# Stacked rows four partitions apart, and projections moved to slots 0 and 1 of a step

## The diff under test

The stacked rows of one part lie four partitions apart, with the 16 rows of both halves of the heads interleaved in one copy. A copy takes one block of heads (`o`), writes 32 partitions of 4 KB each, and has the weights' rows in an order to match; the number of stacking copies of a batch stays 12. Each block of four slots has its own semaphore. The rows between are zeroed, the products take 63 and 64 rows, and a small copy of zeros clears the rows of the maxima for each batch. The next batch (stage N) is transposed in slot 7; queries are projected in slot 0, keys in slot 1, and the uses of the PSUM banks and the work of ScalarE and VectorE follow. The load of batch a+2 and the first half's maxima are now issued behind all stacking copies.

```diff
-MAX_ROW = 3 * DK
+PARTS = 4
+MAX_ROWS = (GROUP_ROWS - 5, GROUP_ROWS - 1)
 RING = 3
-STACKED = 16 * 6 * C
+STACKED = (16 * 7, 16 * 6)
 MAX_STORED = 16 * C
...
         USES = [
-            [("o_a", "D", o_normed, 2, 1), ("o_b", "D", o_normed, 2, 2), ("o_nt", "D", o_nt_copied, 1, 1), ("y", "D", x2_done, 1, 1)],
-            [("c_t", "A", ct_lo_done, 1, 1), ("k", "A", k_lo_done, 2, 2), ("v", "B", v_done, 1, 1)],
-            [("max1", "C", max_t_copied, 2, 2), ("x_t", "A", x_t_copied, 1, 1), ("q", "A", q_lo_done, 2, 2),
-             ("max0", "B", max_t_copied, 2, 1), ("x2_t", "E", state_ready, 2, 2)],
+            [("max1", "C", max_t_copied, 2, 2), ("o_a", "D", o_normed, 2, 1), ("o_b", "D", o_normed, 2, 2),
+             ("o_nt", "D", o_nt_copied, 1, 1), ("y", "D", x2_done, 1, 1)],
+            [("k", "A", k_lo_done, 2, 2), ("v", "B", v_done, 1, 1), ("c_t", "N", ct_lo_done, 1, 1)],
+            [("q", "A", q_lo_done, 2, 2), ("max0", "B", max_t_copied, 2, 1), ("x2_t", "E", state_ready, 2, 2),
+             ("x_t", "N", x_t_copied, 1, 1)],
...
-            def stack_part(at, stack, i, part):
-
-                for c in range(C):
-                    first = c * GROUP_ROWS + i * DK
-                    sp.dma_start(stack[at.ring][first:first + DK, :, :].bitcast(FP32),
-                                 part[:, at.u, c, :].bitcast(FP32)).then_inc(stacked[at.ring], 16)
-
-            def stack_queries(at):
-
-                if at.base >= RING:
-                    sp.wait_ge(st_ready, at.back(RING).count(16, 16))
+            def stack_part(at, stack, i, part, o):
+
+                sp.dma_start(stack[at.ring][i:P:PARTS, o * HC // 2:(o + 1) * HC // 2, :].bitcast(FP32),
+                             part[:, at.u, o, :].bitcast(FP32)).then_inc(stacked[at.ring][o], 16)
+
+            def stack_queries(at, blocks):
+
+                if 0 in blocks:
+                    if at.base < RING:
+                        sp.wait_ge(q_zeroed[at.ring], 1)
+                    else:
+                        sp.wait_ge(st_ready, at.back(RING).count(16, 16))
+                    sp.wait_ge(zeros_done, 1)
+                    sp.dma_start(q_st[at.ring][MAX_ROWS[0]:P:GROUP_ROWS, :, :].bitcast(FP32), zeros[:, :, :]).then_inc(stacked[at.ring][0], 16)
                 sp.wait_ge(q_hi_done, at.count(2, 2))
-                stack_part(at, q_st, 0, q_hi)
-                stack_part(at, q_st, 2, q_hi)
+                for o in blocks:
+                    stack_part(at, q_st, 0, q_hi, o)
+                    stack_part(at, q_st, 2, q_hi, o)
                 sp.wait_ge(q_lo_done, at.count(2, 2))
-                stack_part(at, q_st, 1, q_lo)
-
-            def stack_keys_hi(at):
+                for o in blocks:
+                    stack_part(at, q_st, 1, q_lo, o)
+
+            def stack_keys(at, blocks):
 
                 if at.base < RING:
                     sp.wait_ge(k_ones[at.ring], 1)
                 sp.wait_ge(k_hi_done, at.count(2, 2))
-                stack_part(at, k_st, 0, k_hi)
-                stack_part(at, k_st, 1, k_hi)
-
-            def stack_keys_lo(at):
-
+                for o in blocks:
+                    stack_part(at, k_st, 0, k_hi, o)
+                    stack_part(at, k_st, 1, k_hi, o)
                 sp.wait_ge(k_lo_done, at.count(2, 2))
-                stack_part(at, k_st, 2, k_lo)
+                for o in blocks:
+                    stack_part(at, k_st, 2, k_lo, o)
 
             def store_max(at, half):
 
                 sp.wait_ge(max_t_copied, at.count(2, half + 1))
-                for c in range(C):
-                    first = c * GROUP_ROWS + MAX_ROW
-                    sp.dma_start(q_st[at.ring][first:first + 2, half * (HC // 2):(half + 1) * (HC // 2), :].bitcast(FP32),
-                                 max_t[half][c * HC * TC:(c + 1) * HC * TC, :].bitcast(FP32)).then_inc(max_stored[half], 16)
+                for i in range(2):
+                    sp.dma_start(q_st[at.ring][MAX_ROWS[i]:P:GROUP_ROWS, half * (HC // 2):(half + 1) * (HC // 2), :].bitcast(FP32),
+                                 max_t[half][i * HC * TC:(i + 1) * HC * TC, :].bitcast(FP32)).then_inc(max_stored[half], 16)
...
             for n in range(2):
-                stack_queries(At(n))
-                stack_keys_hi(At(n))
-                stack_keys_lo(At(n))
+                for o in range(C):
+                    stack_queries(At(n), (o,))
+                    stack_keys(At(n), (o,))
                 load(At(n + 2))
...
                 if a:
+                    stack_queries(a, range(C))
+                    stack_keys(a, range(C))
                     if a.base + 2 < B:
                         load(At(a.base + 2))
-                    stack_queries(a)
-                    stack_keys_hi(a)
                 if b:
                     store_max(b, 0)
-                if a:
-                    stack_keys_lo(a)
 
             run_steps(step)
...
-            nc.gpsimd.memset(k_st[1][:, :, :].bitcast(FP32), 1.0).then_inc(k_ones[1], 1)
+            nc.gpsimd.memset(zeros[:, :, :], 0.0).then_inc(zeros_done, 1)
+            nc.gpsimd.memset(q_st[1][:, :, :].bitcast(FP32), 0.0).then_inc(q_zeroed[1], 1)
...
+                nc.gpsimd.memset(k_st[1][:, :, :].bitcast(FP32), 1.0).then_inc(k_ones[1], 1)
+                nc.gpsimd.memset(q_st[2][:, :, :].bitcast(FP32), 0.0).then_inc(q_zeroed[2], 1)
...
-                rows = slice(i * GROUP_ROWS, i * GROUP_ROWS + MAX_ROW)
+                rows = slice(i * GROUP_ROWS, (i + 1) * GROUP_ROWS - 1)
...
-                rows = slice(e * GROUP_ROWS, e * GROUP_ROWS + MAX_ROW + 2)
+                rows = slice(e * GROUP_ROWS, (e + 1) * GROUP_ROWS)
...
-                if b and j == 0:
-                    pe.wait_ge(stacked[b.ring], b.count_of_ring(STACKED))
+                if b and j % 4 == 0:
+                    pe.wait_ge(stacked[b.ring][j // 4], b.count_of_ring(STACKED[j // 4]))
...
                     if j > 0 and c:
                         times_values(c, j - 1)
                     if j == 0:
+                        if c:
+                            if c.base == 1:
+                                pe.wait_ge(wo_bv_added, 1)
+                            transpose_max(st, c, 1, "max1")
                         if a:
-                            transpose_context(st, a)
+                            project_q(st, a)
+                    if j == 1:
                         if d:
-                            if d.base == 0:
-                                pe.wait_ge(wo_bv_added, 1)
                             transpose_outputs(st, d, 0)
-                        if c:
-                            transpose_max(st, c, 1, "max1")
-                    if j == 1:
                         if a:
-                            transpose_x(st, a)
-                        if d:
-                            transpose_outputs(st, d, 1)
+                            project_k(st, a)
                         if st.base == LAST:
                             transpose_state(st, e)
-                    if j == 2 and a:
-                        project_q(st, a)
-                    if j == 3:
-                        if d:
-                            transpose_normed(st, d)
-                        if a:
-                            project_k(st, a)
+                    if j == 2 and d:
+                        transpose_outputs(st, d, 1)
+                    if j == 3 and d:
+                        transpose_normed(st, d)
                     if j == 4:
                         if b:
                             transpose_max(st, b, 0, "max0")
                         if d:
                             project_y(st, d)
-                    if j == 5 and b:
-                        project_v(st, b, 0)
-                    if j == 6:
-                        if e and st.base < LAST:
+                    if j == 5:
+                        if e and st.base < B:
                             transpose_state(st, e)
                         if b:
-                            project_v(st, b, 1)
+                            for t in range(TC):
+                                project_v(st, b, t)
+                    if j == 6 and st.base == B:
+                        transpose_state(st, e)
+                    if j == 7 and n:
+                        transpose_context(st, n)
+                        transpose_x(st, n)
...
-                    act.dma_start(w_raw[:, i, c, :], w.rearrange("(h c r) i -> c r h i", c=C, r=DK)[c]).then_inc(weight_in[i], 16)
+                    act.dma_start(w_raw[:, i, c, :], w.rearrange("(o h c r) i -> o c r h i", o=C, c=C, r=DK)[c]).then_inc(weight_in[i], 16)
...
                         split_max(b, 0)
                     if b:
                         max_of(b, j)
-                    if j == 0 and d:
-                        norm_outputs(d, 0)
-                    if j == 1 and a:
+                    if j == 0 and a:
                         split_context(a)
```

(64 more changed lines are left out.)

## The computation

```python
def xattn(query, key, value):          # query = layernorm(x), key = value = context
    q, k, v = proj(query, Wq, bq), proj(key, Wk, bk), proj(value, Wv, bv)   # B, 16 heads, S, 16
    scores = jnp.einsum('bhqd,bhkd->bhqk', q, k) / jnp.sqrt(jnp.float32(D_K))
    p_attn = jax.nn.softmax(scores, axis=-1)
    x = jnp.einsum('bhqk,bhkd->bhqd', p_attn, v)
    return x.transpose(0, 2, 1, 3).reshape(B, S, HEADS * D_K) @ Wo.T + bo
x = x + jnp.tanh(g_xattn[0]) * xattn(layernorm(x), ctx, ctx)
x = x + jnp.tanh(g_ffn[0]) * ffn(layernorm(x))    # 3 cycles of a 4-layer coupling net, and a twist
```

## Where the time went without the edit

| what | value |
|---|---|
| median of 3 runs | 339.33 us |
| the profiled execution | 339.76 us, span 337.6 us, granted clock 0.87 |
| PE busy | 266.9 us (79%) |
| VectorE busy | 193.5 us (57%) |
| ScalarE busy | 171.1 us (51%) |
| GpSimd busy | 110.4 us (33%) |
| chain that ended last | PE 50%, DMA 17%, SyncE's queue 17% |

### Profiler output for the unedited kernel

The page is one execution under the profiler, slowest core; times in us unless marked ns, Lnnn a source line. Parts: engine busy times, 40 slices in busy tenths (PEclk is TensorE's granted clock), DMA queues, the critical chain, the costliest instruction groups (busy, mean ns, idle before and its releaser), DMA issues.

```text
span 337.6 us, 5571 instructions
## 1 busy us (share of the span) xinstructions
PE 266.9 (79%) x1916; PEld 179.5 (53%) x1916; DVE 193.5 (57%) x477; ACT 171.1 (51%) x364; POOL 110.4 (33%) x151
## 2 busy tenths in 40 slices
PE   2861369929967978986995995997997898999970
PEld 1651256616745755754663673674655585566530
DVE  6451757944874864773773674746112032988746
ACT  2340005615644654663564564647566644566683
POOL 7100430910331332323314005006509159990000
PEclk9995557976997995996997898999897997999995
DMA  7199971891590690591193095000000000000015
GB/s 188 62 135 160 124 168 64 104 88 38 98 121 4 130 122 4 116 122 16 34 123 38 2 132 59 4 4 1 2 2 0 2 0 0 0 3 0 3 62 187
DMA packets 24571, 21.28 MB, mean 63 GB/s; under 512 B 3776, under 2 KB 24512, under 8 KB 24544
## 3 DMA queue, kind: packets, MB, share of 16 engines
q1 hardware_dynamic: 23440, 20.26, 39.5%
q10 hardware_dynamic: 576, 0.52, 0.6%
q0 software_dynamic: 528, 0.14, 0.3%
HBM read 5.97 MB, written 2.10 MB: 24 GB/s over the span
## 4 chain that ended last, share of the span: by engine, by line
PE 50%; DMA 17%; SPq 17%; DVE 6%; ACT 5%; issue 4%; DVEq 1%; POOL 0%; ACTq 0%
SPq L308 14%; DMA k_st<-k_lo 14%; PE bank L684 8%; PE bank L713 7%; PE bank L551 7%; PE bank L581 6%; PE bank L641 6%; PE bank L545 5%; PE bank L704 3%; PE bank L662 3%; SPq L339 3%; PE bank L589 2%; DMA q_st<-max_t 2%; PE bank L722 2%; DVE neg_max L1197 1%
## 5 line engine op out<-in xcount | busy, mean ns | idle before, releaser
L1197 DVE TENSOR_REDUCE neg_max<-bank 128x2 f32<-128x512 f32 x128 | 82.3, 685 | 63.9 <-PE bank L581 63.9
L1020 ACT ACTIVATE probs<-bank 128x512 f32<-128x512 f32 x128 | 69.6, 599 | 48.6 <-PE bank L589 48.6
L581 PE MATMUL bank<-k_st,q_st 48*128 48x256 f32 x256 | 53.8, 355 | 43.1 <-DMA k_st<-k_lo 33.4
L581 PEld LDWEIGHTS bank<-k_st,q_st 48*128 48x128 f32 x256 | 39.0, 225 | 60.0 <-DMA k_st<-k_lo 36.5
L589 PE MATMUL bank<-q_st,k_st 50*128 50x256 f32 x256 | 51.1, 335 | 2.1 <-ACT probs L1020 2.1
L641 PE MATMUL bank<-probs,v_sl 128*32 128x256 f32 x512 | 45.8, 433 | 0.6 <-ACT probs L1020 0.6
L589 PEld LDWEIGHTS bank<-q_st,k_st 50*128 50x128 f32 x256 | 36.9, 210 | 5.6 <-issue 3.0
L441 POOL TENSOR_TENSOR var_eps<-mean_var_all,eps 128x2 f32<-128x2 f32 x8 | 1.6, 195 | 97.0 <-DVE mean_var_all L1238 97.0
L441 POOL TENSOR_TENSOR var_eps<-mean_var,eps 128x2 f32<-128x2 f32 x8 | 1.6, 195 | 88.7 <-DVE mean_var L1221 88.7
L713 PE MATMUL bank<-v_sl,w_sb 128*128 128x512 f32 x48 | 23.7, 616 | 1.8 <-ACT v_sl L938 1.2
L487 POOL TENSOR_SCALAR xr<-x,mean_var_all,rstd_all 128x256 f32<-128x256 f32 x16 | 21.5, 1352 | 0.0
(11 more groups left out here) (184 smaller groups left out, 529.0 us busy)
## 6 DMA issues: line engine op xcount, KB each, us to landing
q_st<-q_hi SPq DMA_DIRECT2D x32, 128.0 KB, 4.2
k_st<-k_hi SPq DMA_DIRECT2D x32, 128.0 KB, 6.6
x_in<-in_x_dram SPq DMA_DIRECT2D x8, 256.0 KB, 2.9
c_in<-in_ctx_dram SPq DMA_DIRECT2D x8, 256.0 KB, 3.5
q_st<-q_lo SPq DMA_DIRECT2D x16, 128.0 KB, 5.5
k_st<-k_lo SPq DMA_DIRECT2D x16, 128.0 KB, 6.6
out_dram<-x SPq DMA_DIRECT2D x8, 256.0 KB, 2.2
q_st<-max_t SPq DMA_DIRECT2D x32, 8.0 KB
```

The lines of the kernel that those rows point to most:

```text
L581: return nc.tensor.matmul(s1_bank[i][:, t * S:(t + 1) * S], q_st[b.ring][rows, j, t * P:(t + 1) * P], k_st[b.ring][rows, j, :], start=True ...
L1020: nc.scalar.activation(probs[:, j % 2, 2 * e_row:2 * e_row + 2, :].rearrange("p i s -> p (i s)"), st_bank[e_row][:, :], ACT.Exp, scale=DK ...
L1197: nc.vector.tensor_reduce(neg_max[:, j // 4, i, j % 4, :], s1_bank[i][:, :].rearrange("p (t s) -> p t s", t=TC), AX.X, ALU.max, negate=Tru ...
```

## Forecast, written ahead of the run

Until 228 us a loop through TensorE and the stacking copies was taken to bound the kernel. 339.3 less 36 (steps) and 6 (start), plus 2 (fill), is 299; extra warm slots made it 297 us, between 286 and 312.

## Timing with the edit

The edit saved 10.9% of the run time.

| | median, us | range, us |
|---|---|---|
| before (4 runs) | 338.53 | 333.78 to 339.42 |
| after (4 runs) | 300.21 | 297.18 to 302.80 |

The ratio is 0.891, with a 95% interval of 0.873 to 0.909: the change makes the kernel 38 us faster. The profiled execution of after took 302.80 us (span 300.9 us); it is the longest of the four, 1.9% above the shortest, but its steps in the middle of the attention are as long as those of a shorter execution with the same order of work (21.55 us each). The difference of the two profiled spans is 36.7 us.

What follows compares the result with a forecast made beforehand.

Steps and rivals of the forecast that it cites:

- wait and slow clock: At each of six step starts, 4.7 us of TensorE's waiting and 1.7 us at the lower clock would go.
- the rows would land 12 to 17 us into a step: Stacking copies in each step: with earlier projections the stacked rows land before the next step wants them.
- the last 1 or 2 us of a step: If 32-partition copies move no faster, the first half's max store lands late and 1 to 2 us per step return.
- The length of a step that is left: Attention steps: 19.6 us by subtraction, 20 to 21 by TensorE's busy time; about 6 us saved at each of six starts.
- the first scores needing half of the copies: Kernel's start: the first scores wait for only the first half of the copies, saving 3 us.
- a shorter wait for the maxima: Kernel's start: the 7.95 us wait for a max store behind other copies shortens, saving 3 us.
- VectorE's fill of a query stack: New fill on VectorE: costs 2 us, part of it hidden in VectorE's waits.
- The rival: Copies across all partitions run at half the rate, steps wait until 28 us, kernel 350 us; chance of slower 0.03.

## Review

### Why the prediction was right, and where its steps were not

**The main cause.** TensorE waited 4.0 to 6.5 us, 4.7 on average, at the start of each of six steps until the last stacking copy had landed, and then ran its first slot at the lower clock. That loop is broken: its waits for key copies fell from 36.5 us to none, six steps from 26.5 to 21.6 us each, which is 29.8 of the 36.7 us between the two profiled spans. The forecast of 297 us, between 286 and 312, met 300.21 us, and the direction and the mechanism (wait and slow clock, both at the step's start) were right. So was the forecast that the rows would land 12 to 17 us into a step: the last copy of the step at 112 us was issued by 122.7 us and takes 2.2 us to land, so about 13 us into it (an estimate). That the number came so close is in part luck: in the profiled executions the six steps gave 6 us less than forecast, the start and the part behind the steps 3 us more.

**What broke the loop.** The forecast credited the earlier projections and kept the wider copies as a condition for keeping the last 1 or 2 us of a step. That attribution failed on both sides. With the new layout of the stacks alone the kernel took 292.63 us, with the new schedule alone 306.11 us, against 337.0 us for the kernel before in the same session. Either is enough to end the waits at the start of the steps: the copies landed in 2.1 us and not in 4.2 to 6.6, or they started earlier. And copies as slow as before cost the new schedule nothing per step: 21.54 us with them, 21.55 without. The gains of the halves, 44 and 31 us, do not add: together they gave 38, less than the layout alone.

**The length of a step that is left.** The forecast took 26.0 us less 4.7 us of waiting and 1.7 us of slow clock, set against TensorE's busy time, and came to about 20 us, a gain of 6 us a step. It is 21.55 us, a gain of 5.0 us a step on average. This is the term that was mis-sized, by 6 us over six steps. The subtraction itself was sound: with the layout alone, where the order of the work is the old one, the step is 20.55 us, TensorE is busy 20.37 of them, and six steps take 36 us less than before, the forecast gain. What was left out is that the new order has a price of its own, 1.0 us a step. The new order puts the low parts of queries and keys, both output normalizations and the input statistics into VectorE's slots 1 to 3, and leaves TensorE's slot 6 with scores only, so that TensorE waits for VectorE. Two runs show this for 0.55 of the 1.0 us: with the statistics moved one slot on the step was 21.22 us, with the value projection split over two slots as well 21.00 us. A step's chain in after shows the link that the first of these moves takes out, from the key's low part to the transposition of the maxima:

```profile
119.98 0.39 DVE k_lo L1253
...
120.77 1.19 DVE neg_max L1207 x2
121.96 0.66 DVE stats L1226 x2
...
123.07 0.19 DVE max_parts L1220
...
123.31 0.28 PE bank L661
```

The cause of the 0.45 us that remain is open. The chain of the last of these runs still passes through VectorE's low part of the keys, between the division of the outputs and the next maxima; what moving that would give was not measured.

**The start of the kernel.** The forecast had 3 us for the first scores needing half of the copies, 3 us for a shorter wait for the maxima, and 2 us of cost for VectorE's fill of a query stack: 4 us net. Measured were 5.4 us up to slot 0 of the second step, and not in these shares. All of it lies ahead of the first scores, which came at 24.61 us and not 30.67. From there to slot 0 of the second step it took 21.9 us, against 21.3 before: the wait for the maxima left the chain, but the time did not get shorter, so that term gave nothing. What gave more is the faster copies, which the forecast did not count here: with the schedule alone and slow copies the first scores came at 30.56 us, with 16 spread partitions, where they still wait for all copies, at 26.37. Waiting for half is worth about the 3 us forecast: with the input statistics moved, where VectorE's first normalization took about as long as in the run with 16 partitions, they came at 23.49 us, of which up to 0.7 us may be the still faster copies.

VectorE's fill took 1.76 us, near the 2 us forecast. A further cost was left out. VectorE's first normalization, 0.55 us of work, took 3.04 us beside GpSimd's fills before the change and 5.12 us after it, where GpSimd has two more fills; in four other profiled kernels with the same fills it took 3.2 to 3.4 us. With the fills held back it took 0.55 us, and the first scores came at 22.53 us.

**The faster copies.** The forecast gave no reason why 32 partitions should be faster. The runs do: 16 adjacent partitions of 8 KB land in 4.2 to 6.6 us, 16 partitions eight apart in 2.4 to 2.9 us, 32 four apart in 2.1 to 2.2 us. In a stretch of copying the queue settled at 97 to 159 GB/s before (slices of 0.4 us, 125 on average) and about 200 GB/s after. There SyncE's pace is the limit: twelve copies of 128 KB are issued in 7.7 us, which is 205 GB/s, while the DMA share is only 0.5 to 0.6. "SBUF — State Buffer" of the Trainium skill, section "Door 1: The DMA port swizzle", says that partitions share DMA ports in groups, and that 16 adjacent ones reach only 4 of 16 ports, for which it states about 109 GB/s. Here copies to adjacent rows, alternating between the two halves of the partitions, ran somewhat above that, at the 125 GB/s just named, and spreading the same number of partitions removed the slowness, as that section would have it.

**The rival.** The way to the other side was that copies across all partitions run at half the rate (350 us). They land in a third to a half of the time.

### What to carry to other kernels

When several changes shorten the same loop, time each alone. The second one can gain nothing, and its own cost (here 1.0 us in a step, and 300.2 us for the kernel where the layout alone has 292.6) then stands unpaid. Work that is moved off one engine's critical place has to be followed through the other engines' orders: look in the chain of a step for pieces of an engine that was not in it before. For copies inside the on-chip memory, look at where the written partitions lie before their number or their sizes.

### What the runs showed of the hardware

- Copies of 128 KB within the on-chip memory, queued one behind another, landed in 4.2 to 6.6 us with 16 adjacent partitions as their target, in 2.4 to 2.9 us with 16 partitions eight apart, and in 2.1 to 2.2 us with 32 partitions four apart.
- VectorE's `TENSOR_SCALAR` from and to on-chip memory does not get on beside GpSimd's fills: two operations of 0.55 us together took 5.12 us and ended about when the third fill did (9.64 + 1.95 = 11.59 us); with the layout alone, and the same fills, the pair took 3.18 us and ended at 10.01, by the end of the second (7.91 + 1.95 = 9.86 us). In the kernel before, beside one such fill and one of 0.98 us, it took 3.04 us; with the fills held back, 0.55 us. So how long it waits differs between executions. In "SBUF — State Buffer" of the Trainium skill, section "A bandwidth-pool intuition that's wrong (but worth ruling out)", of GpSimd and a VectorE operation that uses two ports one fully blocks the other; that the pair took its 0.55 us once the fills were held back agrees with it.
- After the waits of 4.0 to 6.5 us TensorE started at the lower clock: before the change the granted clock was 0.51 to 0.52 from 103.0 to 106.5 us, behind a wait of 4.7 us, and eight products with the values took 1.08 us there in place of 0.64; from 106.5 to 110.0 us it was 1.00. After the change, from 67.5 to 174.6 us, no wait of its matmuls was above 0.6 us, and the granted clock stayed at 1.00 (2.4 GHz).
